# The router's list and place tables move from VectorE to GpSimd, with a new order of the steps

### What does this kernel compute?

```python
def block(x):                       # x: (8, 512, 256)
    h = _layernorm(x) * (1 + ca) + sa
    x = x + ga * linear_attention(h)        # 16 heads of 16, chunks of 128 tokens
    h = _layernorm(x) * (1 + cb) + sb
    return x + gb * ffn(h)

# in ffn: E = 8 experts, K = 2, capacity 512
dot2 = einsum('bsh,eh->bse', x, expert_embeddings).reshape(n, E)
vals, idx = top_k(dot2, K)
weights = softmax(masked)                    # -inf but for the two chosen
ones = (weights > 0)
cap_ones = where(cumsum(ones, axis=0) <= expert_capacity, ones, 0.0)
vals, idx = top_k((weights * cap_ones).T, expert_capacity)
tokens = x_flat[idx.reshape(-1)]             # the rows that each expert gets
```

### What was edited?

GpSimd gets a function `route_places` at the end of its step. It makes `in_list` and `in_slot` for the batches routed in the steps, with 21 instructions; VectorE stops after `part_f` there, and keeps the whole work for the two batches of the tail. TensorE's product of the tables stands behind q of the next step, and its k(0) stands behind scores(2) and waits for `lists`. VectorE's order within a step is changed, and ScalarE's `lower(3)` stands behind v(0).

```diff
--- before.py
+++ after.py
@@ -348,7 +348,12 @@
         w2_in = [sem(f"w2_in{q}") for q in range(2)]
         gathered = [[sem(f"gathered{q}_{t}") for t in range(SLOT_TILES)] for q in range(2)]
         v_bd_on = [sem(f"v_bd_on{p}") for p in range(2)]
-        SMALL = 18
+        SMALL, SMALL_TAIL = 14, 17
+        places_on = sem("places_on")
+
+        def small_before(b):
+
+            return SMALL * min(b.n, BATCH - 2) + SMALL_TAIL * max(b.n - (BATCH - 2), 0)
 
         held = [0]
 
@@ -678,6 +683,24 @@
                 if t == TILES - 1:
                     ins.then_inc(S["row_on"], 1)
 
+            def route_places(b):
+
+                gp.wait_ge(S["small"], small_before(b) + SMALL)
+                wait(gp, S["list_mm"], b.n)
+                for c in range(2 * TILES):
+                    ins = gp.tensor_scalar(in_list[:, c, 2, :], iota_list[:, :],
+                                           part_f[:, 1, c // 2, c % 2:c % 2 + 1], None, ALU.is_equal)
+                ins.then_inc(places_on, 1)
+                for c in range(2 * TILES):
+                    ins = gp.tensor_scalar(in_slot[:, c, :], iota_128[:, :],
+                                           part_f[:, 0, c // 2, c % 2:c % 2 + 1], None, ALU.is_equal)
+                gp.wait_ge(places_on, b.n + 1)
+                gp.tensor_scalar(in_list[:, :, 1, :], in_list[:, :, 2, :], iota_p[:, 0:1], None, ALU.mult)
+                for t in range(TILES):
+                    ins = gp.tensor_scalar(in_list[:, 2 * t:2 * t + 2, 0, :], in_list[:, 2 * t:2 * t + 2, 2, :],
+                                           float(TILES * b.n + t), None, ALU.mult)
+                ins.then_inc(S["slots_on"], 1)
+
             def step(early, front, attend, route):
                 if front and is_first(front):
                     norm1(early)
@@ -696,6 +719,8 @@
                     row_shift(route, range(2, TILES))
                 if early:
                     norm1(early)
+                if route:
+                    route_places(route)
 
             def norm2_tiles(b, at, before):
 
@@ -928,12 +953,13 @@
                     front_kt(front, 0)
                 if route:
                     route_e(route)
-                if attend:
-                    lower(attend, 3)
                 if front and not is_last(front):
                     front_den(front)
                 if front:
                     front_v(front, 0)
+                if attend:
+                    lower(attend, 3)
+                if front:
                     front_v(front, 1)
                     front_kt(front, 1)
                 if early:
@@ -1321,8 +1347,6 @@
                 if front:
                     wait(pe, S["k_tok_on"], 2 * front.n)
                     front_h(front, 1)
-                    if route:
-                        wait(pe, S["lists_on"], route.n)
                     wait(pe, S["v_on"], 2 * front.n)
                     front_h(front, 0)
                 if route:
@@ -1337,10 +1361,14 @@
                     front_q(front, 1)
                     pe.wait_ge(S["h1T_on"], KH * front.n + 2)
                     pe.wait_ge(S["h1_hi_on"], KH * front.n + 2)
+                if before(route):
+                    route_lists(before(route))
+                if attend:
+                    scores(attend, 2)
+                if front:
+                    if route:
+                        wait(pe, S["lists_on"], route.n)
                     front_k(front, 0)
-                if attend:
-                    scores(attend, 2)
-                if front:
                     pe.wait_ge(S["q_on"], KH * front.n + 1)
                     front_k(front, 1)
                 if attend:
@@ -1407,11 +1435,10 @@
                     numerator(attend, 3)
                 if front:
                     scores(front, 0)
-                if route:
-                    pe.wait_ge(S["v_on"], 2 * front.n + 2)
-                    route_lists(route)
 
             def tail(a, r):
+                wait(pe, S["v_on"], 2 * BATCH)
+                route_lists(before(r))
                 out_project(r, 3)
                 update_state(a, 0)
                 scores(a, 1)
@@ -1739,7 +1766,7 @@
                     ins.then_inc(S["small"], 1)
                     done[0] += 1
                     if sync:
-                        wait(dve, S["small"], SMALL * b.n + done[0])
+                        wait(dve, S["small"], small_before(b) + done[0])
                 return done, mark
 
             te = [P, TILES, EXPERTS]
@@ -1823,18 +1850,20 @@
                 mark(v.tensor_scalar(part_i[:, 0, :, :], slot_i[:, :, :], P - 1, None, ALU.bitwise_and),
                      sync=False)
                 mark(v.tensor_scalar(part_i[:, 1, :, :], slot_i[:, :, :], 7, None, ALU.arith_shift_right))
+                wait(dve, S["slots_on"], b.n)
                 mark(v.tensor_copy(part_f[:, :, :, :], part_i[:, :, :, :]))
+                if not in_tail(b):
+                    return
                 shape = [P, 2 * TILES, LISTS]
                 list_no = part_f[:, 1, :, :].rearrange("p t j -> p (t j)").unsqueeze(2).to_broadcast(shape)
                 mark(v.tensor_tensor(in_list[:, :, 2, :], iota_list[:, :].unsqueeze(1).to_broadcast(shape),
                                      list_no, ALU.is_equal))
                 mark(v.tensor_scalar(in_list[:, :, 1, :], in_list[:, :, 2, :], iota_p[:, 0:1], None, ALU.mult),
                      sync=False)
-                mark(v.tensor_tensor(in_list[:, :, 0, :], in_list[:, :, 2, :],
-                                     tile_no[:, :, :].rearrange("p t j -> p (t j)").unsqueeze(2)
-                                     .to_broadcast(shape), ALU.mult))
-                mark(v.tensor_scalar(tile_no[:, :, :], tile_no[:, :, :], float(TILES), None, ALU.add),
-                     sync=False)
+                mark(v.scalar_tensor_tensor(out=in_list[:, :, 0, :],
+                                            in0=tile_no[:, :, :].rearrange("p t j -> p (t j)").unsqueeze(2)
+                                            .to_broadcast(shape), scalar=float(TILES * b.n),
+                                            in1=in_list[:, :, 2, :], op0=ALU.add, op1=ALU.mult), sync=False)
                 for c in range(2 * TILES):
                     ins = v.tensor_scalar(in_slot[:, c, :], iota_128[:, :],
                                           part_f[:, 0, c // 2, c % 2:c % 2 + 1], None, ALU.is_equal)
@@ -1881,40 +1910,39 @@
                     keep_state(attend, 0)
                 if route:
                     mean2(route)
+                if before(route):
+                    route_lists(before(route))
                 if front:
                     q_max(front, 1)
                     k_max(front, 0)
                 if attend:
                     normalise(attend, 0)
                     mask(attend, 2)
+                    residual(attend, 0)
+                if front:
+                    k_max(front, 1)
+                if attend:
+                    keep_state(attend, 1)
+                if front:
+                    k_sum(front, 0)
+                    q_max(front, 0)
+                if attend:
+                    normalise(attend, 1)
+                if front:
+                    k_sum(front, 1)
                 if early:
                     early_stats(early)
-                if attend:
-                    residual(attend, 0)
-                if front:
-                    k_max(front, 1)
-                    k_sum(front, 0)
-                if attend:
-                    keep_state(attend, 1)
-                if front:
-                    q_max(front, 0)
-                if attend:
-                    normalise(attend, 1)
-                if front:
-                    k_sum(front, 1)
                 if attend:
                     residual(attend, 1)
                 if route:
                     keep_logits(route)
                     route_top(route)
-                if attend:
+                    done, mark = chain(route)
+                    route_choose(route, mark)
+                if attend:
+                    normalise(attend, 2)
                     keep_state(attend, 2)
                     mask(attend, 3)
-                if route:
-                    done, mark = chain(route)
-                    route_choose(route, mark)
-                if attend:
-                    normalise(attend, 2)
                 if is_last(front):
                     invert_by_token(front)
                 if route:
@@ -1928,13 +1956,10 @@
                     normalise(attend, 3)
                 if is_last(front):
                     mask(front, 0)
+                if route and not is_last(front):
+                    keep_carry(route)
                 if route:
-                    if not is_last(front):
-                        keep_carry(route)
-                    if not is_last(front):
-                        route_lists(route)
-                if route:
```

(19 more changed lines are left out.)

### Where does the old version spend its time?

One profiled execution on the slowest core, in us unless ns is written; L12 is line 12 of the kernel. 1 busy time (PEld: TensorE's weight loads), 2 busy tenths in 40 slices (PEclk: granted clock), 3 DMA queues, 4 the chain that ended last, 5 costly groups with the idle time before them and its releaser, 6 DMA issues.

```text
span 415.4 us, 10581 instructions
## 1 busy us (share of the span) xinstructions
PE 352.5 (85%) x4042; PEld 296.5 (71%) x4042; DVE 305.2 (73%) x864; ACT 222.7 (54%) x395; POOL 229.4 (55%) x279
## 2 busy tenths in 40 slices
PE   3597889988998988998998999974399999889970
PEld 0456668867877867877877888853299998778860
DVE  7554694799799799799899799688356666556730
ACT  1665545864864864864864873644074455534510
POOL 3322424363583463583583492730758888888664
PEclk9689989999999999999999999995599999999995
DMA  8303412524534533533533425583487887785444
GB/s 245 111 0 67 117 53 46 143 83 106 166 102 112 151 113 89 160 124 92 157 124 105 144 76 142 161 287 116 136 268 154 229 215 153 169 231 128 51 54 49
DMA packets 50284, 54.32 MB, mean 131 GB/s; under 512 B 6837, under 2 KB 42550, under 8 KB 50238
## 3 DMA queue, kind: packets, MB, share of 16 engines
q1 hardware_dynamic: 43070, 40.98, 32.7%
q0 software_dynamic: 7168, 12.72, 15.2%
HBM read 31.84 MB, written 17.65 MB: 119 GB/s over the span
## 4 chain that ended last, share of the span: by engine, by line
PE 30%; DVE 29%; DMA 13%; issue 10%; POOL 5%; ACT 5%; SPq 5%; POOLq 1%; DVEq 0%
DMA x_sb<-x 4%; DMA xg<-token_rows,tok_i 4%; DVE sT L1701 3%; DVE kcum L1667 3%; SPq L482 3%; POOL out L741 3%; DMA out<-x,tok_i 3%; PE quad L1183 3%; PE bank L1241 3%; DVE stat L1646 2%; DVE in_slot L1839 2%; PE quad L1105 2%; PE bank L1212 2%; PE bank L1457 2%; PE bank L1459 2%
## 5 line engine op out<-in xcount | busy, mean ns | idle before, releaser
L741 POOL DMA_INDIRECT out<-x,tok_i x32 | 52.5, 1641 | 16.4 <-issue 8.2
L728 POOL DMA_INDIRECT xg<-token_rows,tok_i x32 | 37.9, 1184 | 25.2 <-DVE tok_i L1994 13.7
L1701 DVE TENSOR_TENSOR sT<-quad,causal_sub 128x512 f32<-128x512 f32 x64 | 40.6, 674 | 3.6 <-PE quad L1183 3.6
L644 POOL TENSOR_TENSOR x<-x_sb,bo_g 128x256 f32<-128x256 f32 x32 | 22.3, 732 | 37.8 <-issue 37.6
L628 POOL TENSOR_TENSOR kcum<-qT,kcum 128x512 f32<-128x512 f32 x16 | 22.0, 1378 | 37.6 <-DVE kcum L1667 19.7
L1019 ACT ACTIVATE in_hi<-quad 128x512 fp32r<-128x512 f32 x32 | 19.1, 598 | 41.0 <-PE quad L1459 40.7
L825 ACT ACTIVATE sT<-quad 128x256 f32<-128x256 f32 x64 | 22.9, 382 | 29.6 <-DVE sT L1701 29.6
L1183 PE MATMUL quad<-qT,k_bd 32*128 32x128 f32 (+1 forms) x1024 | 37.3, 276 | 1.8 <-ACT sT L825 0.9
L1183 PEld LDWEIGHTS quad<-qT,k_bd 32*128 32x128 f32 x1024 | 32.9, 186 | 7.9 <-issue 4.0
L1457 PE MATMUL bank<-w_hi,in_hi 128*128 128x256 f32 x128 | 37.1, 290 | 0.3 <-DVE in_lo L2010 0.3
L1458 PE MATMUL bank<-w_hi,in_lo 128*128 128x256 f32 x128 | 36.2, 283 | 0.0
(11 more groups left out here) (227 smaller groups left out, 989.5 us busy)
## 6 DMA issues: line engine op xcount, KB each, us to landing
x_sb<-x SPq DMA_DIRECT2D x8, 512.0 KB, 3.9
v_bd<-v_tok SPq DMA_DIRECT2D x32, 128.0 KB, 2.8
out<-x SPq DMA_DIRECT2D x8, 512.0 KB, 5.7
token_rows<-mod_all SPq DMA_DIRECT2D x8, 512.0 KB, 4.9
w_sb<-w1T SPq DMA_DIRECT2D x8, 512.0 KB, 4.0
w_sb<-w2T SPq DMA_DIRECT2D x8, 512.0 KB, 5.1
token_rows<-h SPq DMA_DIRECT2D x7, 528.0 KB, 3.6
rden<-rden_rows SPq DMA_DIRECT2D x56, 64.0 KB, 2.3
```

Of the source, the lines that this page charges most:

```text
L644: ins = gp.tensor_tensor(x1[b.p][:, t, :], x_sb[b.p][:, t, :], bo_g[:, :], ALU.add)
L728: gp.indirect_dma_start(out=xg[q][:, t, :], out_offset=None, in_=rows, in_offset=bass.IndirectOffsetOnAxis(ap=tok_i[:, 0, at:at + 1], axis=0),
L741: gp.indirect_dma_start(out=out_rows, out_offset=bass.IndirectOffsetOnAxis(ap=tok_i[:, 1, at:at + 1], axis=0), in_=y_sb[q][:, t, :], in_of ...
L1701: v.tensor_tensor(sT[t % 2][:, 2 * a:2 * a + 2, :, 0:3:2, :].rearrange("p r k c i -> p (r k) c i"), quad_pairs(a)[:, :, :, 0:3:2, :].rearr ...
```

### How fast was the old version?

| what | value |
|---|---|
| median of 3 runs | 415.49 us (414.23 to 419.45) |
| the profiled execution | 417.15 us, span 415.4 us |
| TensorE matmul busy | 352.5 us (85%) |
| VectorE busy | 305.2 us (73%) |
| GpSimd busy | 229.4 us (55%) |
| ScalarE busy | 222.7 us (54%) |
| one routed step (norm2 of one batch to that of the next, 203.00 to 234.00) | 31.0 us |

### What happened to the run time?

Run time went up by 8.9%.

The changed kernel takes 452.6 us (452.35 to 455.53, 4 runs) against 415.84 us of the kernel before in the same comparison: a ratio of 1.0895, 95% interval 1.0843 to 1.0948. It is slower by about 37 us, outside the forecast range. The profiled executions have spans of 450.6 us and 415.4 us, 35.2 us apart; the one before took 417.15 us, a little above its median.

What follows compares the result with a forecast made beforehand. TensorE and VectorE bind the 31.0 us step; the change tightens a ring through GpSimd to 13.7 + 5.8 + 13.5 = 33.0 us. Five steps give +10 us, less slack and the counts' 1 us about +6.5: 422 us, range 408 to 430.

Steps and rivals of the forecast that it cites:

- The ring: Routed steps: `part_f`, GpSimd's tables to norm2, `xhat`, exponentials, `q_max`, next `part_f` close a loop of 33.0 us against 31.0.
- GpSimd's price of the tables: Behind `part_f`, GpSimd's 21 table instructions take an estimated 5.8 us, from 0.28 us for 128x128 and about 0.24 for small ones.
- The two other terms of the ring: In a routed step, 13.5 us from `bo_g` to `q_max`, and 13.7 us from `q_max` to `part_f` with `early_stats`.
- The last step: Slack in the first and last routed steps helps bring +10 us at full effect down to about +6.5 us.
- The gain at the counts: Router's choice ahead of `mask(3)` shrinks TensorE's 1.3 us idle before the counts, worth about 1 us a step.
- The direction: Whole kernel about 6.5 us slower; chances: slower by over 2% 0.40, within 2% 0.47, faster by over 2% 0.13.
- the likeliest case: Whole kernel at 422 us, about +6.5 us; within 2% was given 0.47.
- The strongest case on the other side: GpSimd's small instructions are shorter or overlap VectorE's work, the loop doesn't bind, six steps gain 1 us each: 409 us.

### Why was the prediction wrong?

**The main cause.** GpSimd's tables take 10.85 us of an in-order queue that feeds the next step's norm2, where VectorE had made them in 2.6 us. With the tables back on VectorE and every other line as changed, the kernel took 421.8 us in place of 452.6, so this placement costs about 31 of the 37 us. The rest, about 5 us, came with the new orders.

**The ring: right.** The prediction said that the tables, `bo_g`, `x`, `wog`, norm2, `xhat`, the exponentials, `q_max` and VectorE's work up to the next `part_f` would form a closed ring that sets the step. After the change GpSimd is busy without a gap from the tables to `shift`, and ScalarE waits for it. With TensorE's product moved to late in the next step, the kernel stayed at 453.4 us, and ScalarE waited 6.62 us for GpSimd. With that and the eight `in_slot` instructions back on VectorE, GpSimd's stretch was 4.36 us shorter and the step 4.37 us.

**The failed term: GpSimd's price of the tables, 5.8 us forecast, 10.85 measured.** The forecast took 0.28 us for a 128x128 instruction from a selection at the start of the program, and 0.24 us for the small ones from instructions with 4 columns. Measured: 0.60 to 0.68 us with 128 columns (eight in 5.40 us), 0.34 us with 32 (eight in 2.74), 0.94 with 256, 0.42 with 64. The neighbour row was of another operation. Nor do the two prices give 5.8 us: 8 x 0.28 + 13 x 0.24 = 5.4, and the forecast names no row for the other 0.4. The two other terms of the ring were 0.4 and 1.2 us too long: 13.1 for 13.5 us from `bo_g` to `q_max`, and 12.5 for 13.7 us from `q_max` to `part_f`. The sum is 36.5 us a step in place of 33.0; the two that came out too long hid 1.6 of the 5 us by which the tables were underrated.

The Trainium skill, GPSIMD Engine Reference, section 4.1 "Engine selection", sends elementwise work to VectorE and calls GpSimd about half as fast with two inputs, but roughly at line rate with one. The trace agrees with the advice and not with the second figure: the eight one-input `in_slot` instructions took 5.40 us on GpSimd and 1.38 us on VectorE, 3.9 times as long (4.64 us in the last routed step, 3.4 times). Here the measurement decides.

**The last step: missed.** The prediction counted on slack in the first and last routed steps. There was none in the last one: in the profile before, norm2 of the last routed batch stands right behind `wog`, without idle time, unlike the 2.45 us of the steps between.

```profile
259.28 1.43 POOL L651 TENSOR_TENSOR wog<-wo_sb,ga_all 128x256 f32<-128x256 f32 x2
260.79 0.23 POOL L657 TENSOR_SCALAR var<-mv 128x4 f32<-128x4 f32 x1
```

This step lost 8.6 us, more than any other. With the tables back on VectorE it took 29.3 us against 26.8 before, so 6.1 of the 8.6 belong to the placement and 2.5 to the new orders. The first routed step had no slack to give either: it ended 5.0 us late, near the 5.3 of the steps between.

**The gain at the counts: wrong in sign.** The prediction expected 1 us a step from the router's earlier choice. The wait before the counts did vanish. But with the orders alone and the tables on VectorE the step took 31.9 us and not 31.0: TensorE waits 0.71 us for `oT` and 0.74 us for `q_max` instead, and k(0) stands behind scores(2) and the product. TensorE's waits add up to 2.5 us in that step, against 2.4 before: one bubble was traded for several. Which of the reorderings costs the time no run shows, as they were tried only together. In the changed kernel VectorE needs 12.4 us from `q_max` to the end of `part_f` in place of 11.9, with `early_stats` inside.

**The sum.** The ring is 36.5 us in place of 33.0. Up to the first gather the loss is 5.0 us by the end of the first routed step, 21.3 in the four between, 8.6 in the last and 0.7 in the tail, and nothing stands against it: 35.5 us there and 37 in all, in place of 6.5. The direction was named and the likeliest case was too mild by far. The strongest case on the other side, 409 us with short or overlapping GpSimd instructions, found no support: they were longer, and nothing overlapped them within the ring.

**What was only a symptom.** TensorE idled 2.92 us at the product and then ran 4 us at a granted clock of 0.58, between the levels of 1.2 and 2.4 GHz. It looks like the main loss in the waits, and it ran beside GpSimd's longer route. With the product moved away, TensorE idled 3.02 us for `wog` instead, and the kernel was no faster. And the changed kernel has a routed step with the same wait (2.93 us) and a clock of 1.00 throughout: it lasted 36.5 us, like the others. The Trainium skill, TensorE: Matmul & The Clock Gate, Part 1, says that the clock falls to half after idling. The trace agrees in the steps with 0.50 and 0.58 behind the wait, and the step that kept 1.00 shows that a wait of this length does not always bring it.

### What carries over to other kernels?

Before work moves to an engine that looks idle, price it by a row of the same operation, width and type on that engine; where no row has it, forecast with a range of at least a factor of two (here 5.8 us forecast was 10.85, 1.9 times). Then look at what stands behind it in that engine's order, in every step and in the last one too: 55% busy said little here, and 2.45 us of slack before norm2, none in the last routed step, said much. Two waits that end at the same instruction are worth only the later one, so find the last before mending the conspicuous one. And look at where idle time goes when its cause is removed: here it only moved to the next wait.

### What did the runs show of the hardware?

- GpSimd's one-input `tensor_scalar` costs by the column: 0.36 us with 32 and about 0.6 us with 128 columns in bf16, so by an estimate from these two 2.5 ns a column, with about 0.28 us fixed; 256 columns took 0.93 us. A two-input fp32 addition of 256 columns takes 0.70 us on the same engine (four in 2.79), so the one-input form is no cheaper than the two-input one.
- bf16 is little faster there than fp32 (0.6 against 0.7 us), and a scalar from a tile costs about 0.15 us more than a constant (0.68 against 0.53), though the one with the constant multiplied and the other compared.
- GpSimd slows beside some work of VectorE. The same eight `in_slot` instructions took 5.40 us in the steps, where VectorE's two `h_lo` subtractions fall into them (0.67 us from 212.33, 0.74 us from 213.59), and 4.64 us in the last routed step, where there are none. Of the eight, the one at 212.29 took 1.10 us and the one at 213.95 took 0.85, and the others 0.59 to 0.60. In the kernel before, the two `wog` took 1.90 us in a step with both `h_lo` beside them and 1.43 us in the last routed step, without; and in the run with `in_slot` on VectorE, `bo_g` took 1.13 us in place of 0.73 while one `h_lo` ran (0.69 us from 233.75). The Trainium skill, GPSIMD Engine Reference, section 1 "Specifications", says that GpSimd shares its SBUF interfaces with VectorE and names contention with VectorE's instructions that have two SBUF inputs. `h_lo` has two, and the times agree, but no run took it away to show it.
